# Row maxima of short rows found together: several heads in one bank, one mask and one reduction

## The diff under test

The 16 steps of a group become 11. Tile 0 of all four heads is one step (four products of 128 columns side by side in a bank), tile 1 is two steps of two heads (256 columns each), tiles 2 and 3 keep a step per head. A step has one mask product, whose moving side is the 128-column mask repeated by a stride of zero and whose output is strided over the heads, and one reduction with one, two or four results per partition. The first product of a bank has start set, the others don't. Beside the attention, steps get 2, 1, 1, 2, 1, 1, 2, 1 maxima instead of 2 each; 22 instead of 32 are found ahead, and the expert pieces are spread over them anew (16 pieces, one after every 1.25 steps of maxima instead of every 2). The transposition of the maxima moves from step 6 to step 4 of the next group.

```diff
--- before.py
+++ after.py
@@ -71,17 +71,21 @@
 
 STEPS = T * GH // R
 OT_AT = 5
-MT_AT = 6
-TURN = (0, 3, 1, 2)
+MT_AT = 4
+
+TOGETHER = ((3, (0,)), (0, (0, 1, 2, 3)), (2, (0,)), (1, (0, 1)), (3, (1,)), (2, (1,)), (1, (2, 3)),
+            (3, (2,)), (2, (2,)), (3, (3,)), (2, (3,)))
+PER = len(TOGETHER)
 LAG = 3
-MAXIMA = G * SOFT
+MAXIMA = G * PER
 PAIRS = G * STEPS
 
 
-AHEAD, BESIDE_FROM = (2 * SOFT, 2 * SOFT), (0, 0)
-
-
-MAX1_SHARE = (0, 0, 0, 0, 0, 4, 4, 4, 4, 4, 4, 4, 4)
+AHEAD = (2 * PER, 2 * PER)
+BESIDE_SHARE = ((2, 1, 1, 2, 1, 1, 2, 1) * 2,) * 2
+
+
+MAX1_SHARE = (0, 0, 0, 0, 0, 3, 3, 3, 3, 3, 3, 2, 2)
 MAX_FROM, MAX_TO = 4, 6
 BANK, PLACES = 4, 12
 
@@ -174,8 +178,9 @@
 
 def maximum_beside(a, n):
 
-    k = R * (n - BESIDE_FROM[a]) + AHEAD[a]
-    return [k + i for i in range(R) if AHEAD[a] <= k + i < MAXIMA]
+    share = BESIDE_SHARE[a]
+    k = AHEAD[a] + sum(share[:n])
+    return list(range(k, k + share[n])) if n < len(share) else []
 
 
 def places_beside(a, n):
@@ -186,7 +191,7 @@
 
 def last_turn(a):
 
-    return BESIDE_FROM[a] + (MAXIMA - AHEAD[a]) // R + 1
+    return len(BESIDE_SHARE[a]) + 1
 
 
 def weighed_first(u):
@@ -226,9 +231,8 @@
         "ffn": output(1) + hidden(2, 0) + hidden(2, 1) + both(3),
     }
     pieces = both(4) + both(5)
-    assert 2 * len(pieces) <= AHEAD[0]
     for k, piece in enumerate(pieces):
-        places["max", 2 * k + 1] = [piece]
+        places.setdefault(("max", 1 + k * (AHEAD[0] - 2) // len(pieces)), []).append(piece)
     places.update({
         "out0": hidden(6, 0) + output(5, (0, 1)), "norm1": hidden(6, 1), "rms1": output(5, (2, 3)),
         "xn1T": hidden(7, 0) + output(6, (0, 1)), "hT": output(6, (2, 3)), "c": hidden(7, 1), "v1": output(7),
@@ -275,7 +279,7 @@
             expert(*item)
 
     def maxima(a, n):
-        g, i = divmod(n, SOFT)
+        g, i = divmod(n, PER)
         use(BANK + smax_bank(a, n), "smax", a, g, i)
         if g and i == MT_AT:
             use(BANK + mt_bank(a, g - 1), "mT", a, g - 1)
@@ -1249,11 +1253,12 @@
 
             def row_maxima(b, a, g, i):
 
-                t = TURN[i % T]
-                width, at = (t + 1) * P, i // T * T + t
-                s = psum[:, bank(b, "smax", a, g, i), 0:width]
+                t, heads = TOGETHER[i]
+                width, m = (t + 1) * P, len(heads)
+                s = psum[:, bank(b, "smax", a, g, i), 0:m * width].rearrange("p (m n) -> p m n", m=m)
+                to = maxima[:, g % 2, :].rearrange("p (j t) -> p j t", t=T)[:, heads[0]:heads[0] + m, t]
                 dve.wait_ge(*fill(b, "smax", a, g, i))
-                dve.tensor_reduce(maxima[:, g % 2, at:at + 1], s, AX.X, ALU.max)\
+                dve.tensor_reduce(to, s, AX.X, ALU.max)\
                     .then_inc(*frees(b, "smax", a, g, i))
 
             def negate_maxima(b, a, g):
@@ -1517,18 +1522,21 @@
 
             def scores_q(b, a, g, i):
 
-                r, cc, t = i // (SOFT // R), i // T % (GH // R), TURN[i % T]
-                c = g * GH // R + cc
+                t, heads = TOGETHER[i]
+                width, m = (t + 1) * P, len(heads)
                 k = product(b, "smax", a, g, i)
-                pe.matmul(psum[:, k, 0:(t + 1) * P], qs[:, C * r + c, t * P:(t + 1) * P],
-                          ks[:, c, 0:(t + 1) * P], start=True, stop=True)
-
-                pe.matmul(psum[:, k, t * P:(t + 1) * P], ident_b[:, :], hidden[:, 0, :], start=False, stop=True,
-                          skip_group_check=True).then_inc(*ends(b, "smax", a, g, i))
+                for n, head in enumerate(heads):
+                    r, cc = divmod(head, GH // R)
+                    c = g * GH // R + cc
+                    pe.matmul(psum[:, k, n * width:(n + 1) * width], qs[:, C * r + c, t * P:(t + 1) * P],
+                              ks[:, c, 0:width], start=(n == 0), stop=True, skip_group_check=True)
+                to = psum[:, k, 0:m * width].rearrange("p (m n) -> p m n", m=m)[:, :, t * P:width]
+                pe.matmul(to, ident_b[:, :], hidden[:, 0, :].unsqueeze(1).to_broadcast([P, m, P]),
+                          start=False, stop=True, skip_group_check=True).then_inc(*ends(b, "smax", a, g, i))
 
             def turn_maxima(b, a, g):
                 k = product(b, "mT", a, g)
-                pe.wait_ge(*drain(b, "smax", a, g, SOFT - 1))
+                pe.wait_ge(*drain(b, "smax", a, g, PER - 1))
                 pe.transpose(psum[0:SOFT, k, 0:P], maxima[:, g % 2, :], ident).then_inc(*ends(b, "mT", a, g))
 
             def scores_k(b, a, g, i):
```

## The program it belongs to

```python
q = _rope((x @ Wq.T).reshape(b, n, H, HD).transpose(0, 2, 1, 3))   # b=4, n=512, H=16
k = _rope((x @ Wk.T).reshape(b, n, H, HD).transpose(0, 2, 1, 3))
scores = jnp.einsum('bhqd,bhkd->bhqk', q, k) * SCALE + add_mask    # causal
attn = jax.nn.softmax(scores, axis=-1)
out = jnp.einsum('bhqk,bhkd->bhqd', attn, v)
...
h = silu(einsum('td,edf->tef', t, w1)) * einsum('td,edf->tef', t, w3)  # 8 experts
y_e = einsum('tef,efd->ted', h, w2)
```

## The kernel as it stood

| | |
|---|---|
| time, median of 3 | 990.03 us |
| profiled execution | 985.9 us, span 984.0 us |
| TensorE busy | 879.0 us (89%) |
| VectorE busy | 555.4 us (56%) |
| ScalarE busy | 465.4 us (47%) |
| mean granted clock | 0.979 |
| row maxima, L1256 | 229.1 us in 512 instructions; 84.0 us idle before them, 83.0 of it until L1526 |
| weight load of L1523 | waits 81.7 us for L1256 |
| share of L1256 in the chain that ended last | 8.7% |
| VectorE busy in 280 to 290 us (beside expert products, ahead of an attention) | 9.34 us of 10 |
| VectorE busy in 420 to 430 us (in the second attention) | 6.83 us of 10 |

### One profiled run, no edit

How to read it: one execution, slowest core, us unless ns; L and a number is a source line. 1 busy time by engine, 2 the same in 40 slices (tenths; PEclk the granted TensorE clock), 3 DMA queues, 4 the chain that set the end, 5 groups by cost and what they waited for, 6 DMA issues and landing times.

```text
span 984.0 us, 22848 instructions
## 1 busy us (share of the span) xinstructions
PE 879.0 (89%) x9320; PEld 536.5 (55%) x9368; DVE 555.4 (56%) x1533; ACT 465.4 (47%) x842; POOL 171.3 (17%) x327
## 2 busy tenths in 40 slices
PE   4489689899999999899999999999999999989797
PEld 2145366566554666647454556656555566656555
DVE  4472346664595445673777255765668354665344
ACT  1245276543335467553315657644324647655221
POOL 3000265011000154300100045301100026500100
PEclk9799699999999999999999999999999999999899
DMA  7400010000400020000400011000220001000000
GB/s 278 132 2 15 8 43 2 3 2 12 55 1 2 1 56 19 3 2 2 61 5 3 1 40 35 3 2 2 36 30 2 3 18 46 3 2 2 1 0 11
DMA packets 22743, 23.30 MB, mean 24 GB/s; under 512 B 5232, under 2 KB 21488, under 8 KB 22128
## 3 DMA queue, kind: packets, MB, share of 16 engines
q1 hardware_dynamic: 20192, 19.42, 8.8%
q10 hardware_dynamic: 2448, 2.43, 0.8%
HBM read 9.26 MB, written 1.05 MB: 10 GB/s over the span
## 4 chain that ended last, share of the span: by engine, by line
PE 69%; DVE 14%; ACT 6%; POOL 4%; issue 4%; DMA 2%; ACTq 1%; SPq 0%; DVEq 0%; POOLq 0%
PE psum L1647 11%; PE psum L1557 8%; PE psum L1523 7%; DVE maxima L1256 7%; PE psum L1542 5%; PE psum L1790 5%; PE psum L1660 5%; PE psum L1857 3%; PE psum L1596 3%; PE psum L1824 2%; PE psum L1545 2%; PE psum L1798 2%; PE psum L1526 2%; PE psum L1587 2%; PE psum L1566 2%
## 5 line engine op out<-in xcount | busy, mean ns | idle before, releaser
L1256 DVE TENSOR_REDUCE maxima<-psum 128x1 f32<-128x128 f32 (+3 forms) x512 | 229.1, 484 | 84.0 <-PE psum L1526 83.0
L918 ACT ACTIVATE probs<-psum 128x1024 f32<-128x1024 f32 (+3 forms) x256 | 173.5, 705 | 166.2 <-PE psum L1545 164.8
L1523 PE MATMUL psum<-ks,qs 128*128 128x128 bf16 (+3 forms) x512 | 144.9, 307 | 37.1 <-DVE maxima L1256 19.3
L1647 PE MATMUL psum<-hT,w_w 128*128 128x512 f32 x256 | 124.5, 610 | 1.7 <-DVE wide L1354 1.3
L1542 PE MATMUL psum<-qs,ks 128*128 128x256 bf16 (+3 forms) x512 | 109.9, 300 | 9.1 <-DVE maxima L1256 3.7
L1523 PEld LDWEIGHTS psum<-ks,qs 128*128 128x128 bf16 x512 | 49.2, 97 | 120.3 <-DVE maxima L1256 81.7
L1526 PE MATMUL psum<-hidden,ident_b 128*128 128x128 bf16 x512 | 108.2, 220 | 0.0
L1557 PE MATMUL psum<-probs,v_aug 128*12 128x512 f32 (+3 forms) x1024 | 93.1, 436 | 0.0
L759 POOL TENSOR_TENSOR var_eps<-mv,w_eps 128x4 f32<-128x4 f32 x8 | 1.6, 202 | 463.1 <-DVE mv L1198 463.1
L1076 ACT ACTIVATE a_bd<-sT 32x256 f32<-32x256 f32 x192 | 78.8, 410 | 2.3
L1660 PEld LDWEIGHTS psum<-w_w,wide 128*128 128x128 f32 x512 | 64.2, 192 | 24.0 <-issue 19.4
(11 more groups left out here) (153 smaller groups left out, 1243.1 us busy)
## 6 DMA issues: line engine op xcount, KB each, us to landing
w_w<-in_w SPq DMA_DIRECT2D x3, 1024.0 KB, 8.7
qs<-parts SPq DMA_DIRECT2D x48, 64.0 KB
ks<-parts SPq DMA_DIRECT2D x36, 64.0 KB
w_qkv<-in_qkv SPq DMA_DIRECT2D x1, 1536.0 KB, 6.8
qs<-parts SPq DMA_DIRECT2D x48, 32.0 KB
ks<-parts SPq DMA_DIRECT2D x48, 32.0 KB
x_sb<-in_x SPq DMA_DIRECT2D x4, 256.0 KB, 3.0
qs<-m_hi SPq DMA_DIRECT2D x64, 2.0 KB
```

The lines of the kernel that those rows point to most:

```text
L918: act.activation(probs[:, n % P_RING, :, 0:width], psum[:, k:k + R, 0:width], ACT.Exp, scale=(1.0 / HD0, 1.0 / HD1 ** 0.5)[a])\
L1256: dve.tensor_reduce(maxima[:, g % 2, at:at + 1], s, AX.X, ALU.max)\
L1523: pe.matmul(psum[:, k, 0:(t + 1) * P], qs[:, C * r + c, t * P:(t + 1) * P], ks[:, c, 0:(t + 1) * P], start=True, stop=True)
L1647: ins = pe.matmul(psum[:, k + i, :], w[("w1", "w3")[i]][:, e, fc * P:(fc + 1) * P], hT[:, :], start=True, stop=True)
```

## Timing with the edit

Change in run time: -3.0%.

The kernel after takes 959.07 us (median of 4 runs, 957.95 to 961.0) beside 989.27 us for the kernel before. The ratio is 0.9696 with a 95% interval of 0.9681 to 0.9712, so 30.2 us or 3.0% faster. That lies inside the stated range of 956 to 980 us; the gain is 8.5 us more than the 21.7 us of the sum. Beside the first four experiments the kernel before took 988.87 us. Beside the last two, two of its seven runs took 1417.32 and 2094.5 us, and its time there is the median of the five others, 989.7 us.

The account below looks back on a forecast made before the run. The prediction took VectorE's row-maxima reductions and bank handovers to be on the path: 16 us beside the attention plus 5.7 us beside expert products, 21.7 us, from 990.0 to about 968 us, range 956 to 980 us.

Parts of the forecast that it names:

- the sum: Whole kernel: 16 us from 16 groups beside attention plus 5.7 us from eight beside expert products, 21.7 us saved.
- What bounds the kernel there: Attention steps: VectorE's reductions and the handing over of banks are on the path, not hidden; TensorE's weight load waits 81.7 us.
- The size of VectorE's part: Row-maxima reductions of a four-head group: 7.74 us falls to 7.03 us, 0.71 us less.
- The size of the handovers: Banks passed between TensorE and VectorE: 16 per group become 11, saving 0.3 us per group beside the attention.
- a group beside the attention: Each of 16 attention groups with maxima beside: 1.0 us back of the 2.88 us that maxima cost there.
- The masks: TensorE, per group: five of sixteen mask products go with their weight loads; no separate size given.
- Maxima ahead, beside expert products: Eight groups beside expert products, VectorE busy 9.34 of 10 us: 8 x 0.71 = 5.7 us saved.
- Maxima ahead, beside the second layer's units: Eight groups beside the second layer's units, VectorE freer and TensorE full: nothing saved.
- The other side: Steps with two full banks hold up score products; losing 0.3 us net per group gives 1000 us; chance of slower 0.04.

Follow-up runs that it names:

- the first four experiments: Kernel after with reductions, masks, or both per head again: 961.72, 959.65, 961.46 us; kernel before with shorter reductions: 981.69 us.
- the last two: Kernel after with a bank, mask and reduction per head, order kept: 1009.43 us; kernel after with its fills beside an attention bunched two to a step: 970.8 us.
- the kernel with both apart: Kernel after with one mask product and one reduction per head again, banks still filled for several heads: 961.46 us, ratio 0.9736 to the kernel before.

## Review

### Why the time came inside the range, but not by the reason given

The main cause: several heads now share one bank, so a group of four heads hands 11 banks from TensorE to VectorE and back instead of 16. With each head put in a bank of its own again, all else in the place and order of the kernel after, with masks and reductions per head, the kernel took 1009.43 us; with the shared banks and the same masks and reductions it took 961.46 us. The 160 handovers are 48 us, 0.30 us each in that order, and TensorE's weight loads for these scores waited 78.3 us for reductions with the banks apart and 34.5 us with them shared. The kernel before has 16 handovers too, in an older order that suits them better: the new order alone, with a bank per head, costs some 20 us (1009.43 us against 989.7 us beside it), the shared banks give back 48 us, and the net is 27.4 us (961.46 us against 988.87 us beside it). Merging the instructions adds about 2 us (961.46 to 959.07).

Point by point:

- **What bounds the kernel there.** I said that the reductions and the handing over of banks are on TensorE's path. Right, though the share of the reductions in the chain that ended last was 7% in the profile of the kernel before, and not the 8.7% of my table or the 9% of the prediction; no term of the sum rests on it. TensorE's weight load for these scores waited 81.7 us for reductions before and 26.8 us after. With the reductions of the kernel before made shorter, and nothing else changed, it took 981.69 us instead of 988.87 us.
- **The size of VectorE's part: the step that failed.** I took 0.71 us of reduction per group from the mean durations (4 x 282 against 688, 2 x 411 against 688), and all of it as gain. Both halves were too large. First, reductions that follow each other at once overlap in the rows, so a sum of durations overstates the work. In the first batch of the kernel before, where VectorE has little else to do, 22 reductions took 9.21 us:

```profile
43.09 9.21 DVE L1256 TENSOR_REDUCE maxima<-psum 128x1 f32<-128x512 f32 x22 [0.24 <-PE psum L1526]
```

  Their means add up to 5 x (282 + 688 + 411 + 553) + 688 + 411 = 10.77 us, 74 ns more at each of 21 joints. The Trainium skill says in Perfetto Trace Analysis, Optimizing Scalar/DVE Operations, that part of an instruction's profiled time overlaps with the next one. This trace agrees, with the 74 ns. The row maxima of two groups in that stretch, from the first start to the last end, took 14.09 us before (32 reductions) and 13.54 us after (22): 0.27 us less per group. Over the whole kernel the reductions kept VectorE busy for 229.1 us before and 213.3 us after, 15.8 us less, where the durations by form add up to 24.0 us less (247.6 to 223.6). Second, not all of VectorE's time is on the path: with 20.1 us taken from VectorE in the kernel before, the end came 7.2 us sooner. And with the reductions of the kernel after made one per head again it took 961.72 us, so merging them is worth 2 to 3 us, where the sum had 17 us (24 groups x 0.71 us) resting on it.
- **The size of the handovers.** I put 0.3 us on the five handovers that a group loses. They were worth 1.5 us in the new order (47.97 us over 32 groups), and 0.86 us net of what the order costs (27.4 us over 32). The two errors ran against each other, which is why 1.0 us for a group beside the attention came out near the measured 0.80 to 1.11 us. That was luck: the right number for mostly the wrong reason. One of the 16 groups, the first of the second batch, gained nothing in the profiled execution (10.32 us before and after). With the reductions or the masks put back alone it took 9.35 and 9.27 us; why it differs stays open.
- **The masks.** I named five of sixteen mask products with their weight loads as saved, without a term of their own. With the masks put back alone the kernel took 959.65 us: they are worth nothing that can be measured.
- **Maxima ahead, beside expert products.** I expected 1.42 us per batch, and the stretch fell from 69.98 to 68.59 us, 1.39 us. Here too the size fits and the reason doesn't: with reductions one per head again the stretch was 68.72 to 68.73 us in the later batches, and with a bank per head 73.2 us in the third batch. I had also counted one stretch too many: the first batch has no expert products beside its maxima. Its first activation came 1.25 us later than before (58.72 against 57.47 us), after a first fill that waited longer for a DMA (it began at 43.55 against 42.12 us).
- **Maxima ahead, beside the second layer's units: the second miss.** I expected nothing, since VectorE is freer there and TensorE full. The stretch gave 0.9 to 2.3 us per batch. VectorE is not free at its end. The chain of waits before, at the entry to the second attention of the second batch, goes from VectorE to TensorE and back once more before the first score product (L1542):

```profile
410.28 0.70 DVE maxima L1256
410.98 0.05 issue
411.03 0.34 PE psum L1523
411.37 0.07 PE psum L1526
411.44 0.02 issue
411.46 0.57 DVE maxima L1256
412.03 0.14 issue
412.16 0.59 PE psum L1542 x2
```

  and after, one run of reductions and no product between:

```profile
401.26 0.32 DVE a_sum L1464
401.58 1.07 DVE maxima L1261 x2
402.66 0.14 issue
402.79 0.59 PE psum L1550 x2
```

  From the end of the sum `a_sum` to that product it is 2.10 us before (410.06 to 412.16) and 1.21 us after (401.58 to 402.79). That is 0.9 us of the 2.3 us in this batch; the rest was not followed up. The averages of the kernel before, 4.4 to 6.6 us of VectorE in each 10 us from 350 to 400 us, hid this end, where VectorE was busy 9.69 of 12 us.
- **Where the whole gain lies.** By the same distances in the two profiled executions, summed over the batches: groups with maxima beside them 14.0 us (forecast 16), the stretches with expert products 3.9 us (forecast 5.7), the stretches with the second layer's units 6.8 us and the groups without maxima 3.2 us (forecast nothing for both), less 1.25 us at the start, which follows a later DMA. So the forecast was short by what it had put at nothing.
- **The other side.** I named steps with two full banks that hold up the score products, at 1000 us. That mechanism is real, but it doesn't win: with the same fills bunched two to a step the kernel took 970.8 us, 11.7 us more than with them spread, and still 19 us under the kernel before beside it (989.7 us).

Open is how much of those 11.7 us is the distance between fills and how much the larger VectorE work per step, how the 20 us that the new order costs with a bank per head are made up, and what a handover costs in the old order; no run took them apart.

### What to carry to other kernels

When an in-order engine fills small buffers for another and gets them back, count handovers before durations: give each buffer as much as it holds, and use the lower number to space the fills, for the instructions behind a waiting fill wait too. Look for that in a run where the order stays and only the number of handovers changes, for here the order and the sharing worked against each other. Don't multiply mean durations from a trace into savings where the instructions run back to back; take the busy time of a stretch, or the distance from the first start to the last end. And look at the end of a stretch by itself before you call an engine free in it.

### What the runs showed of the hardware

- A mask product whose moving side repeats 128 columns by a stride of zero, over the places of four heads in a bank, took 0.38 us for 512 columns; four products of 128 columns with the same stationary side, back to back, took 0.39 us with their loads hidden:

```profile
295.16 0.10 PEld L1534 LDWEIGHTS psum<-hidden,ident_b 128*128 128x128 bf16 x1
...
295.21 0.38 PE L1534 MATMUL psum<-hidden,ident_b 128*128 128x512 bf16 x1
```

  Rows of the kernel with both apart (294.72, 0.39, x4) stand above. With the merged products taken apart the kernel took 959.65 us instead of 959.07 us, so merging them gained nothing that can be measured.
- A reduction over 512 columns of a bank took 682 to 686 ns with one, two or four results per partition, two or four of them written four places apart.
- A second reduction on a bank already granted costs less than its row says: 57 ns of VectorE's busy time for each of 160, where the saving per merged reduction worked out from the mean durations was 142 ns.
- The Trainium skill, Perfetto Trace Analysis, Optimizing Tensor Performance, Matmuls, advises that independent groups rotate through banks so that one is emptied while the next is filled. Two or three banks did so here, and TensorE's weight loads still waited 81.7 us for reductions; with 11 fuller banks per group instead of 16, in a new order, they waited 26.8 us. So the rotation by itself did not hide the reductions.
